# A graph network of four layers: first-layer products and the adding walk stream 128 columns in place of 64 or 65

## The edit

In the first layer (`mlp` false), the product of `sums` streams 128 columns of the gathered rows, from column 1 on, in place of the last 65, and the vector reads the last 65 columns of its result; the first 64 columns of those buffers are cleared once. The product of `add_rows` streams all 128 columns of the block's table in place of 64, and the vector reads the first 64. In the adding walk each product streams 128 columns from the start of a record, in place of 64; each buffer is 64 columns longer for that, and the added part is cleared once. The third layer keeps its products.

```diff
--- before.py
+++ after.py
@@ -550,11 +550,17 @@
     negT_p = bank[1].bitcast(BF16)[:, 0:G * P].rearrange("p (g n) -> p g n", g=G)
     atT_p = bank[1][0:G * RECD, 3 * P:4 * P]
     mx_p = bank[2].rearrange("p (g n) -> p g n", g=G)
-    sum_p = bank[3][:, 0:G * (D + 1)].rearrange("p (g d) -> p g d", g=G)
+    if mlp:
+        sum_p = bank[3][:, 0:G * (D + 1)].rearrange("p (g d) -> p g d", g=G)
+    else:
+
+        sum_w = bank[3].rearrange("p (g n) -> p g n", g=G)
+        sum_p = sum_w[:, :, P - D - 1:P]
     me_p = (bank[3] if mlp else bank[4])[:, 3 * P:3 * P + G]
+    wide = width if mlp else P
 
     def z_p(two):
-        return bank[0 if mlp else 5 + two][:, 0:G * width]
+        return bank[0 if mlp else 5 + two][:, 0:G * wide]
 
     def loaded(g):
         return 16 * G * g.use
@@ -637,7 +643,10 @@
                 after(pe, s.sum_link, g.c * G, alone=True)
                 after(pe, s.nme_done, g.c, alone=True)
                 for i in range(G):
-                    last = pe.matmul(sum_p[:, i, :], k.ph[:, g.two, i, :], k.rows[:, g.at, i, D:2 * D + 1], start=True, stop=True)
+                    if mlp:
+                        last = pe.matmul(sum_p[:, i, :], k.ph[:, g.two, i, :], k.rows[:, g.at, i, D:2 * D + 1], start=True, stop=True)
+                    else:
+                        last = pe.matmul(sum_w[:, i, :], k.ph[:, g.two, i, :], k.rows[:, g.at, i, 1:2 * D + 1], start=True, stop=True)
                 last.then_inc(s.s_done, 1)
 
             def turn_one_hots(g):
@@ -674,7 +683,7 @@
                     pe.matmul(z_p(0), k.atT[:], k.wqe4[:], start=True, stop=False, skip_group_check=True)
                 for i, b in enumerate(blocks):
                     last = pe.matmul(zp[:, i, :], k.hotT[:, g.at, i, :],
-                                     k.tab[:, ds(b, 1), 0:width].rearrange("p a d -> p (a d)"),
+                                     k.tab[:, ds(b, 1), 0:wide].rearrange("p a d -> p (a d)"),
                                      start=not mlp, stop=(not mlp or i == G - 1), skip_group_check=True)
                 last.then_inc(s.z_done, 1)
 
@@ -704,6 +713,7 @@
             start = Links(v, s.start_link, 4)
             start.run(layer // 2)
             if layer == 0:
+                v.memset(k.rows[:, :, :, 0:D], 0.0)
                 v.memset(k.rows[:, :, :, 2 * D:2 * D + 1], 1.0).then_inc(s.ones_set, 1)
             v.wait_ge(s.table_in, 16 * (layer + 1))
 
@@ -750,7 +760,7 @@
                 after(v, s.gathered[g.at], loaded(g))
                 after(v, s.z_done, g.c + 1)
                 t = k.tmp[:].rearrange("p (g d) -> p g d", g=G)
-                v.tensor_tensor(t, z_p(g.two).rearrange("p (g d) -> p g d", g=G), k.rows[:, g.at, :, columns],
+                v.tensor_tensor(t, z_p(g.two).rearrange("p (g d) -> p g d", g=G)[:, :, 0:D], k.rows[:, g.at, :, columns],
                                 ALU.add).then_inc(s.z_added, 1)
                 after(v, s.z_added, g.c + 1)
                 v.scalar_tensor_tensor(k.lr[:], k.tmp[:], 0.2, k.tmp[:], ALU.mult, ALU.max).then_inc(s.lr_done, 1)
@@ -906,7 +916,7 @@
     s = k.s
 
     def edges(g):
-        return k.seg[:, g.at].rearrange("p (i f) -> p i f", i=SEG)
+        return k.seg[:, g.at, 0:SEG * RECS].rearrange("p (i f) -> p i f", i=SEG)
 
     with nc.Block() as block:
         @block.sync
@@ -916,23 +926,26 @@
             def load_segments(g):
                 after(sp, s.r_sum, g.n - R + 1)
                 off = table_values(nc, mybir.EngineType.SP, k.offs[2], g.n, 1, z.E)[0]
-                sp.dma_start(k.seg[:, g.at], k.recs_dram[ds(off, SEG * P), :].rearrange("(p i) f -> p (i f)", i=SEG)
+                sp.dma_start(k.seg[:, g.at, 0:SEG * RECS], k.recs_dram[ds(off, SEG * P), :].rearrange("(p i) f -> p (i f)", i=SEG)
                              ).then_inc(s.r_loaded[g.at], 16)
             in_turns(sp, z.SEGS, 0, 0, [((0,), load_segments)])
 
         @block.tensor
         def _(pe):
+            pe.wait_ge(s.r_clear, 1)
+
             def sums(g):
                 after(pe, s.r_hot, g.n + 1, alone=True)
                 after(pe, s.r_acc, g.n - R + 1, alone=True)
                 for i in range(SEG):
-                    last = pe.matmul(k.bank[g.at][:, 0:D], k.ph[:, g.two, i, :], edges(g)[:, i, 0:D],
+                    last = pe.matmul(k.bank[g.at][:, 0:P], k.ph[:, g.two, i, :], k.seg[:, g.at, i * RECS:i * RECS + P],
                                      start=i == 0, stop=i == SEG - 1)
                 last.then_inc(s.r_sum, 1)
             in_turns(pe, z.SEGS, 0, 0, [((0,), sums)])
 
         @block.vector
         def _(v):
+            v.memset(k.seg[:, :, SEG * RECS:], 0.0).then_inc(s.r_clear, 1)
             v.wait_ge(s.table_in, 32)
             blocks = []
 
@@ -1402,7 +1415,8 @@
         k.neg = shared[:, 0:half].bitcast(BF16).rearrange("p (r g n) -> p r g n", r=R, g=G)
 
         k.hotT = shared[:, half:3 * half].rearrange("p (r g n) -> p r g n", r=R, g=G)
-        k.seg = shared[:, 0:R * SEG * RECS].rearrange("p (r f) -> p r f", r=R)
+        seg = SEG * RECS + P - D
+        k.seg = shared[:, 0:R * seg].rearrange("p (r f) -> p r f", r=R)
         k.nstat = sb("nstat", [P, 3, NBK])
         k.b128 = sb("b128", [P, P * z.SJ], BF16)
         k.fresh = sb("fresh", [P, z.STEPS], BF16)
@@ -1522,7 +1536,7 @@
                 "table_in", "s_done", "eh_done", "ehT_done", "negT_done", "hotT_done", "z_done", "e_done", "z_added",
                 "dd_done", "cc_done", "nme_done", "ph_done", "now_done", "dp_done", "neg_done", "me_done", "ms_done", "ones_set",
                 "start_link", "lo_done", "lr_done", "att_done", "sum_link",
-                "x_lo", "x_hot", "x_out", "x_turned", "x_hotT", "x_tail", "x_z", "x_rows", "r_lo", "r_hot", "r_sum", "r_acc",
+                "x_lo", "x_hot", "x_out", "x_turned", "x_hotT", "x_tail", "x_z", "x_rows", "r_lo", "r_clear", "r_hot", "r_sum", "r_acc",
                 "w_sum", "w_hot", "w_acc", "w_acc1", "w_lo",
                 "newton_link", "z_kept", "h0_done", "first_done", "t_done", "h1_done", "second_done", "dot_done", "logit_done",
                 "own_in", "q_out", "ss_set", "top_set", "top_done", "self_diff", "self_exp", "nvar_done", "nsqrt_done", "norm_done", "h_out",
```

## What the kernel has to compute

```python
def _L0_gnn_ref(x, edge_index, W_l, W_r, att, bias):
    x_l = x @ W_l
    x_r = x @ W_r
    e = jax.nn.leaky_relu(x_l[src] + x_r[dst], NEG_SLOPE) @ att
    e_max = jax.ops.segment_max(e, dst, num_segments=N)
    e_exp = jnp.exp(e - e_max[dst])
    denom = jax.ops.segment_sum(e_exp, dst, num_segments=N)
    alpha = e_exp / denom[dst]
    out = jax.ops.segment_sum(alpha[:, None] * x_l[src], dst, num_segments=N)
    return out + bias

def _L1_gnn_ref(x, row, col, value, size):
    gathered = value[:, None] * x[col]
    return jax.ops.segment_sum(gathered, row, num_segments=size)

edge_index = jnp.stack([src, dst])
h = jnp.maximum(_layernorm(x, axis=-1), 0.0)
x = x + _L0_gnn_ref(h, edge_index, L0_gnn_W_l, L0_gnn_W_r, L0_gnn_att, L0_gnn_bias)
h = jnp.maximum(_layernorm(x, axis=-1), 0.0)
x = x + _L1_gnn_ref(h, src, dst, edge_weight, 12500)
```

## The kernel as it stood

| stretch of the span, us | stage | PE busy | VectorE busy | GpSimd busy | granted clock | DMA, GB/s |
|---|---|---|---|---|---|---|
| 4000 to 4400 | first layer's edges | 400.00 | 309.73 | 244.80 | 1.00 | 28 |
| 6000 to 6400 | spread_rows | 198.45 | 125.92 | 304.69 | 1.00 | 35 |
| 8400 to 8800 | adding walk | 371.98 | 213.94 | 0.00 | 1.00 | 73 |
| 10000 to 10400 | third layer's edges | 306.43 | 286.58 | 141.47 | 0.83 | 29 |
| 15000 to 15400 | fourth layer's edges | 154.60 | 181.68 | 302.50 | 0.50 | 27 |

### One profiled run, no edit

One profiled execution on the slowest core, in us unless ns is written; L12 is line 12 of the kernel. 1 busy time (PEld: TensorE's weight loads), 2 busy tenths in 40 slices (PEclk: granted clock), 3 DMA queues, 4 the chain that ended last, 5 costly groups with the idle time before them and its releaser, 6 DMA issues. The chain is left out here.

```text
span 17051.7 us, 304091 instructions
## 1 busy us (share of the span) xinstructions
PE 9679.3 (57%) x49436; PEld 8609.7 (50%) x49437; DVE 10739.4 (63%) x42544; ACT 4893.3 (29%) x17581; POOL 8394.7 (49%) x8728
## 2 busy tenths in 40 slices
PE   1000001999999444444995577777777775333334
PEld 1000001999999444444994466666666664333333
DVE  9999993777777533332554477777777776444442
ACT  0022222554544211111001355555555553000001
POOL 0277777666666377777000133333333332677772
PEclk9999999999999999999999988888888887555555
DMA  0000001111111211111221111111111112211112
GB/s 15 13 14 15 15 15 18 28 28 28 28 28 28 27 35 35 35 35 33 73 74 28 27 29 29 29 29 29 29 29 29 29 29 25 33 27 28 27 28 23
DMA packets 1531766, 492.36 MB, mean 29 GB/s; under 512 B 1300174, under 2 KB 1419782, under 8 KB 1531374
## 3 DMA queue, kind: packets, MB, share of 16 engines
q0 software_dynamic: 279040, 306.31, 8.7%
q1 hardware_dynamic: 1252334, 182.62, 7.1%
HBM read 393.01 MB, written 98.20 MB: 29 GB/s over the span
## 5 line engine op out<-in xcount | busy, mean ns | idle before, releaser
L580 POOL DMA_INDIRECT rows<-a_dram,win x1760 | 1660.1, 943 | 4594.0 <-DMA win<-recd_dram 4163.1
L529 POOL DMA_INDIRECT recd_dram<-rec,pos_st x1680 | 1680.3, 1000 | 1207.9 <-ACT pos_st L452 694.9
L580 POOL DMA_INDIRECT rows<-xl_dram,win x1760 | 1675.5, 952 | 1058.2 <-DMA win<-recd_dram 617.9
L837 POOL DMA_INDIRECT recs_dram<-rows,place x1760 | 1710.8, 972 | 713.8 <-issue 527.8
L988 POOL DMA_INDIRECT rows<-h_dram,win x1760 | 1667.3, 947 | 782.3 <-issue 535.0
L647 PE MATMUL bank<-identb,shared 128*128 128x128 bf16 x3520 | 436.7, 264 | 2486.6 <-DVE shared L743 2485.6
L1001 PE MATMUL bank<-rows,ph 128*128 128x64 f32 x3520 | 853.3, 424 | 1531.6 <-DMA rows<-h_dram,win 1531.6
L647 PEld LDWEIGHTS bank<-identb,shared 128*128 128x128 bf16 x3520 | 375.8, 138 | 2496.9 <-issue 2488.3
L1001 PEld LDWEIGHTS bank<-rows,ph 128*128 128x128 f32 x3520 | 783.5, 328 | 1601.3 <-issue 1601.3
L617 ACT ACTIVATE ph<-eh,nme 128x128 f32<-128x128 f32 x3520 | 1124.5, 390 | 1488.7 <-DVE nme L781 1453.9
L676 PEld LDWEIGHTS bank<-tab,shared 128*128 128x128 f32 x7040 | 1280.5, 265 | 220.7 <-issue 220.6
(11 more groups left out here) (241 smaller groups left out, 21853.6 us busy)
## 6 DMA issues: line engine op xcount, KB each, us to landing
win<-recd_dram SPq DMA_DIRECT2D x5280, 10.5 KB
shared<-recs_dram SPq DMA_DIRECT2D x520, 134.0 KB, 2.1
rows<-xl_dram,win POOLq DMA_INDIRECT x1760
recs_dram<-rows,place POOLq DMA_INDIRECT x1760
rows<-a_dram,win POOLq DMA_INDIRECT x1760
win<-recs_dram SPq DMA_DIRECT2D x1760, 1.5 KB
rows<-h_dram,win POOLq DMA_INDIRECT x1760
recd_dram<-rec,pos_st POOLq DMA_INDIRECT x1680
```

The lines of the kernel that those rows point to most:

```text
L529: pool.indirect_dma_start(k.recd_dram, bass.IndirectOffsetOnAxis(ap=k.pos_st[:, half, c:c + 1].bitcast(U32), axis=0), k.rec[:, half, c, :] ...
L580: pool.indirect_dma_start(k.rows[:, g.at, i, columns], None, table, bass.IndirectOffsetOnAxis(ap=k.win[:, g.at, i, 0:1].bitcast(U32), axis ...
L837: pool.indirect_dma_start(k.recs_dram, bass.IndirectOffsetOnAxis(ap=k.place[:, g.at, i:i + 1].bitcast(U32), axis=0), k.rows[:, g.at, i, 0: ...
```

## Expected

TensorE paced both changed stages at 1.2 GHz; at a higher clock VectorE would bound them. 17,053 - 224 (adding walk) - 48 (first layer) + 5 (added clears) = about 16,790 us, range 16,590 to 17,010.

## Timing with the edit

The edit saved 1.6% of the run time.

The changed kernel takes 16,777.48 us, the median of four executions (16,773.1 to 16,792.17), beside 17,055.46 us for the kernel before (17,043.17 to 17,059.1, four executions). The ratio is 0.9841, with a 95% interval of 0.9829 to 0.9853: 278 us less. The profiled execution took 16,792.17 us, and its span is 16,790.4 us.

What follows compares the result with a forecast made beforehand.

Steps and rivals of the forecast that it cites:

- Width costs nothing there: In the first layer and adding walk, wider products cost TensorE nothing; one and 65 columns differ by only 70 ns.
- The clock's reading of 1.00 was not the real level: Both changed stages run at 1.2 GHz despite the early 1.00, the third layer mostly at 2.4.
- More columns raise the clock: Doubling the streamed columns in the first layer and adding walk raises both to 2.4 GHz at least in part.
- Then VectorE is the limit: At the raised clock VectorE bounds both stages, the first layer's walk and the adding walk.
- VectorE's other gaps: In the adding walk, VectorE's gaps besides its 0.45 us wait a segment look like its own issue and stay.
- The adding walk's term: In the adding walk, about 0.43 us of VectorE's wait goes in each of 520 segments, 224 us.
- The first layer's term: In the first layer, VectorE's wait for TensorE of 0.11 us a group goes in 440 groups, 48 us.
- The strongest way to the other side: Clock stays at 1.2 GHz; first layer's wider products add 15 ns a record, 106 us, giving 17,160 us; slower had 0.05.

## Looking back

### Why the prediction was right, and where its sizes were off

The main cause of the 278 us (261 us between the two profiled executions) is that streaming more columns raised TensorE's clock in two stages that had run at 1.2 GHz, until VectorE paced them. It is seen in work that the change did not touch: the one-column product of the first layer fell from 348 to 250 ns a record, and the weight loads of the adding walk, the same before and after, from 333 to 192 ns (medians). So it is the clock, and not a quicker form of product. In the adding walk the product of twice the columns takes 300 ns where the narrow one took 421, and the walk is 193.5 us shorter; the first layer's walk is 69.8 us shorter. With the adding walk widened alone the kernel was 199 us faster and its first layer unchanged.

**Width costs nothing there.** The prediction took the weight load to set the pace of a product. This held: where the changed kernel's first layer runs at the low clock (it reads 0.50 from 4202.7 to 4204.4 us), eight load records of the 128-column product take 1.83 us, as eight of the 64-column product did before (1.82 us). At the high clock, 2 us earlier, eight loads of the kernel's other wide product took 0.97 us. The first fence is the kernel before, the second the changed kernel, both in order of time (start, length, engine).

```profile
4203.21 1.82 PEld L676 LDWEIGHTS bank<-tab,shared 128*128 128x128 f32 x8
```

```profile
4202.72 1.83 PEld L685 LDWEIGHTS bank<-tab,shared 128*128 128x128 f32 x8
```

**The clock's reading of 1.00 was not the real level.** The prediction took it so, because products at 1.00 were as slow as those of the last walk at 0.50 (421 and 424 ns). This held: with only the first layer's work altered, the untouched adding walk read 0.50 with the same 421 ns a record as it had at 1.00. In these traces the reading stays at 1.00 until the clock first changes; after that it agrees with the durations. The Trainium skill, in "TensorE: Matmul & The Clock Gate", section "What's actually happening", says that the throttled state is the default and that activity releases it. The traces agree on the default, with both stages at the low level before; but the busy time on a page of the profile did not tell that activity here: TensorE was busy for all 400 us of the first layer's stretch at the low level, and after the change for 306 us at a granted clock of 0.83. The Trainium skill's section "Seeing it yourself" on the same page warns that clock events in traces have been seen to be unreliable; this case's reading of 1.00 at 421 ns a record bears that out.

**More columns raise the clock.** This held for the change, and the runs narrowed it. A fifth product of one column beside the adding walk's four narrow ones left the record at 421 ns and cost 189 us: one more product, its loads and a fuller queue did not raise the clock. A fifth product of 256 columns beside narrow ones, which brings the columns of a segment to those of the change, gave a clock of 0.55 only, and the kernel was 320 us slower. Beside four wide products, a fifth of 128 columns gave 0.89 and a fifth of one column 0.85, and the walk with more to stream was 31 us shorter, in single executions. So what helped is columns in the products that are there; as many columns in a product of their own, with loads of its own, hardly did. Why the chip's clock tells the two apart stays open.

**Then VectorE is the limit.** This held in the first layer, and was shown without the clock: with a part of TensorE's work there left out, at a clock of 0.53, the stage shortened by 61.1 us of the 69.8 us. In the adding walk it rests on the trace: VectorE's wait for the product fell from 0.45 to 0.07 us a segment, and in a stretch at the full clock a segment takes 1.16 us in which VectorE waits for nothing. VectorE is not the whole of that limit. In every eighth segment both engines pause (VectorE for 1.5 us, as before the change); with these pauses and the waits that are left the mean segment takes 767.6/520 = 1.48 us. The prediction took VectorE's other gaps to stay, and this one did.

**The sizes.** The adding walk's term was too large: 224 us predicted, 193.5 measured. It assumed that the whole wait of 0.45 us a segment but 0.02 would go; 0.07 us stayed, since the clock there is 0.92 and not full throughout (the waits lie in and just behind the short stretches in which it reads 0.50), and (0.45 - 0.07) x 520 = 198 us is what the waits say. The first layer's term was too small: 48 us predicted, 69.8 measured. It counted only VectorE's marked wait for TensorE, 0.11 us in each of 440 groups. That wait went entirely, 50 us over the stage. Of the other 20 us, 17 lie in VectorE's busy time over the stage, which fell from 2,122 to 2,105 us for the same operations; the cause of that was not tested. That the two errors, 30 us too much and 22 too little, nearly cancel is luck, so the sum came closer than its terms.

The strongest way to the other side, that the clock stays low and the first layer's wider products lengthen it to 17,160 us, did not come about: the clock rose in both stages.

### What to carry to other kernels

Where TensorE makes many small float32 products, each with weight loads of its own, and is busy all the time, compare the duration of the same record between stages before trusting the granted clock. Here the same 65-column product took 418 ns in one stage and 271 in another, and a weight load of one form 333 ns at the low level and 192 at the high one. Columns that cost nothing beside the load can then pay by raising the clock, but put them into the products that are there; a product added for their sake brings loads of its own, and with narrow neighbours it cost 320 us. What the higher clock is worth is what the next engine leaves: look up how long that engine waits for TensorE. VectorE waited 0.11 us a group in the first layer and 0.45 us a segment in the walk, and the stages shrank by 0.16 and 0.37 us. Look apart at gaps that come once in a turn of the loop: the walk's pause of 1.5 us was marked as a wait for TensorE before, and did not shrink with it.

### What the runs showed of the hardware

- Until the clock first changes, the record reads 1.00, while products take the time of the 0.50 level: 421 ns a record at both readings in the same walk.
- TensorE can be busy without a break at the low level: for all 400 us of a stretch of the first layer with narrow products, while with wider ones it was busy for 306 us at a granted clock of 0.83.
- A kernel that streams more can be quicker: the walk took 841.3 us with a fifth product of 128 columns, and 872.5 us with one of a single column (one execution each).
- A fifth product between narrow ones drew the clock only to 0.55, though a segment had as many columns as in the changed kernel, where it read 0.92.
